# Attention block kernel: scale of M from its squares, filler products in the opening, probabilities times values as fp32 products

### Which function is being tuned?

```python
def reference(x, ctx_1024, Wq, bq, Wk, bk, Wv, bv, weight):     # x (16, 512, 256), ctx (16, 64, 256)
    h = layernorm(x)
    q, k, v = h @ Wq.T + bq, h @ Wk.T + bk, h @ Wv.T + bv
    att = softmax(where(causal, q @ k.T * 256 ** -0.5, min))
    x = x + att @ v
    h = layernorm(x)                                            # ctx is w1, v1 and w2 at once
    s = h @ ctx.T
    x = x + (gelu(s) * s) @ ctx
    h = layernorm(x) @ hadamard(256)
    scale = max(abs(h)) / 7                                     # per row, 4 bits
    hq = clip(round(h / scale), -8, 7) * scale
    wq = ternary(weight) * mean(abs(weight), axis=1)
    return x + hq @ wq.T
```

### What does the change do?

The scale of M comes from the sum of its squares (ScalarE, `Square` with an accumulator) in place of the largest magnitudes (VectorE); the high half of M is written by ScalarE. The bias product goes ahead of M, all four tiles of the first batch are normalised by VectorE, and filler products stand between the small products of the opening. The high half of the transposed input is written by both engines, one half each. The low half of the value weights moves from GpSimd to VectorE, with one pass of ScalarE less. The second batch's statistics are handled in two halves. The values and the transposed probabilities are each copied once in fp32, by either engine, and multiplied as fp32 products in place of three fp16 products. The order of several calls changes.

```diff
@@ -88,9 +82,9 @@
             b, first, n = UNITS[u]
             return score_bank(b, first + 1)[:, 0:n * C] if n == 2 else score_bank(b, first)[:, C:2 * C]
-        W_BANK, WF_BANK = bank(0, 3), bank(1, 3)
+        W_BANK, WF_BANK = bank(1, 0), bank(1, 3)
         M_PART = [bank(1, 1 + kc)[:, 0:C] for kc in range(KC)]
-        TOTAL = [bank(0, 2)[:, 0:1], bank(1, 0)[:, 0:1]]
+        TOTAL = [bank(0, 2)[:, 0:1], WF_BANK[:, 0:1]]
         wq_sb = sb("wq_sb", [P, KC, C], F32)
...
@@ -266,8 +260,8 @@
             x_half(0, 1)
             sp.wait_ge(ld_wq, 16)
             sp.wait_ge(ld_x[0][0], 16)
+            sp.dma_start(wvT_sb[:], wvT).then_inc(ld_wv, 16)
             sp.wait_ge(ld_x[0][1], 16)
-            sp.dma_start(wvT_sb[:], wvT).then_inc(ld_wv, 16)
             x_half(1, 0)
             x_half(1, 1)
             sp.dma_start(late_sb[:], late).then_inc(ld_late, 16)
...
@@ -350,8 +339,8 @@
             constants()
             input_rstd(0, slice(0, NH), 1)
             input_rstd(0, slice(NH, NT), 2)
-            value_weights_lo()
-            input_rstd(1, slice(0, NT), 3)
+            input_rstd(1, slice(0, NH), 3)
+            input_rstd(1, slice(NH, NT), 4)
             input_with_bias(0)
             unit_rstd(1, 0)
             input_with_bias(1)
@@ -376,11 +365,30 @@
         @block.scalar
         def _(act):
-            def input_hi(b):
-                for kc in range(KC):
+            def input_hi(b, halves):
+                for kc in halves:
                     act.wait_ge(xT_psum, KC * b + kc + 1)
                     nc.scalar.activation(xT_hi[b][:, kc, :], bank(b, kc)[:], ACT.Copy, scale=XN_UP)\
-                        .then_inc(xT_hi_ready, 1)
+                        .then_inc(xT_hi_ready[b][kc], 1)
+
+            def bias_norm():
+
+                act.wait_ge(w_psum, 1)
+                nc.scalar.activation(bias_sq[:], W_BANK[:, 0:KC], ACT.Square, scale=V_DOWN, accum_out=redw[:, 0:1])\
+                    .then_inc(w_norm, 1)
+
+            def m_norms():
+
+                for kc in range(KC):
+                    act.wait_ge(m_psum, kc + 1)
+                    nc.scalar.activation(wv_sq[:, kc, :], M_PART[kc], ACT.Square, scale=V_DOWN,
+                                         accum_out=redm[:, kc:kc + 1]).then_inc(m_norm, 1)
+
+            def m_high():
+                act.wait_ge(m_scale_ready, 1)
+                for kc in range(KC):
+                    nc.scalar.activation(m_hi[:, kc, :], M_PART[kc], ACT.Copy, scale=wsc[0][:, 0:1])\
+                        .then_inc(m_hi_ready, 1)
             def normalise_input(b, tiles, count):
                 act.wait_ge(shift0_ready, count)
@@ -397,7 +405,6 @@
             def value_weights_hi():
                 act.wait_ge(wv_scale_ready, 1)
                 nc.scalar.activation(wv_hi[:], wvT_sb[:], ACT.Copy, scale=wsc[1][:, 0:1]).then_inc(wv_hi_ready, 1)
-                nc.scalar.activation(wv_scaled[:], wvT_sb[:], ACT.Copy, scale=wsc[1][:, 0:1]).then_inc(wv_scaled_ready, 1)
             def weights_abs():
                 act.wait_ge(ld_wf, 16)
@@ -411,11 +418,10 @@
                     nc.scalar.activation(q_hi[b][:, mc, :], bank(b, 2 + mc)[:], ACT.Identity,
                                          bias=q_bias[:, mc:mc + 1]).then_inc(q_hi_ready, 1)
-            def value_hi(b):
-                for j in range(NH):
-                    act.wait_ge(v_psum, NH * b + j + 1)
-                    nc.scalar.activation(v_hi[b][:, 2 * j:2 * j + 2, :], bank(b, j)[:].rearrange("p (i c) -> p i c", i=2),
-                                         ACT.Copy, scale=V_SCALE).then_inc(v_hi_ready, 1)
+            def value_taken(b, j):
+                act.wait_ge(v_psum, NH * b + j + 1)
+                nc.scalar.activation(v_sb[b][:, 2 * j:2 * j + 2, :], bank(b, j)[:].rearrange("p (i c) -> p i c", i=2),
+                                     ACT.Copy).then_inc(v_ready[b][j], 1)
             def exps(b, tiles):
                 for i in tiles:
@@ -426,12 +432,12 @@
                                          bias=ebias[b][:, i:i + 1], scale=exp_scale[:, 0:1],
                                          accum_out=psums[b][:, i:i + 1]).then_inc(prob_ready, 1)
-            def prob_hi(b, tiles):
+            def prob_taken(b, tiles):
                 for i in tiles:
                     w = (i + 1) * P
                     act.wait_ge(pT_psum, NT * b + i + 1)
-                    nc.scalar.activation(pT_hi[b][:, i, 0:w], score_bank(b, i)[:, 0:w], ACT.Copy,
-                                         scale=P_SCALE).then_inc(pT_hi_ready, 1)
+                    nc.scalar.activation(pT[b][:, i, 0:w], score_bank(b, i)[:, 0:w], ACT.Copy)\
+                        .then_inc(pT_ready[b][i], 1)
             def normalise(u):
                 b = UNITS[u][0]
@@ -477,30 +483,32 @@
                                          scale=qs[u][:, j:j + 1]).then_inc(ffn_taken_ready[u], 1)
             act.dma_start(early_sb[:], early).then_inc(ld_early, 16)
-            normalise_input(0, (0, 1), 1)
+            bias_norm()
+            m_norms()
+            m_high()
             value_weights_norm()
-            input_hi(0)
+            input_hi(0, (0,))
             value_weights_hi()
             query_hi(0)
+            value_taken(0, 0)
             weights_abs()
-            value_hi(0)
-            normalise_input(1, (0, 1, 2, 3), 2)
+            normalise_input(1, (0, 1), 1)
+            normalise_input(1, (2, 3), 2)
             exps(0, (0, 1))
-            input_hi(1)
-            prob_hi(0, (0, 1))
+            input_hi(1, (0, 1))
+            prob_taken(0, (0, 1))
             exps(0, (2, 3))
             query_hi(1)
-            value_hi(1)
-            prob_hi(0, (2, 3))
+            value_taken(1, 0)
+            prob_taken(0, (2,))
             exps(1, (0, 1))
             normalise(0)
-            prob_hi(1, (0, 1))
+            prob_taken(1, (0, 1))
             exps(1, (2,))
             exps(1, (3,))
-            prob_hi(1, (2,))
+            prob_taken(1, (2,))
             normalised_taken(0)
             gelu(0)
-            prob_hi(1, (3,))
             normalise(1)
             normalised_taken(1)
             normalise(2)
@@ -603,31 +611,23 @@
                 dve.wait_ge(x3_ready, u + 1)
                 unit_stats(2, u, x3).then_inc(stats_ready[2], 1)
-            def rows_of_m(kc):
-
-                dve.wait_ge(m_psum, kc + 1)
-                nc.vector.tensor_reduce(redm[:, kc:kc + 1], M_PART[kc], AX.X, ALU.max,
-                                        apply_absolute_value=True).then_inc(m_absmax, 1)
-
-            def largest_bias():
-
-                dve.wait_ge(w_psum, 1)
-                link(nc.vector.tensor_reduce(redw[:], W_BANK[:, 0:KC], AX.X, ALU.max, apply_absolute_value=True))
-                nc.vector.tensor_scalar(redw_min[:], redw[:], G_MIN, None, ALU.max).then_inc(w_absmax, 1)
+            def least_norm():
+
+                dve.wait_ge(w_norm, 1)
+                nc.vector.tensor_scalar(redw_min[:], redw[:], NORM_MIN, None, ALU.max).then_inc(w_norm_min, 1)
             def m_scales():
                 dve.wait_ge(m_total, 1)
-                link(nc.vector.tensor_scalar(pw[0][:].bitcast(I32), TOTAL[0].bitcast(I32), EXPONENT, None,
-                                             ALU.bitwise_and))
-
-                link(nc.vector.tensor_scalar(wsc[0][:].bitcast(I32), pw[0][:].bitcast(I32), -1.0,
-                                             (254.0 + 7.0) * 2.0 ** 23, ALU.mult, ALU.add))
-
-            def m_high():
-                for kc in range(KC):
-                    nc.vector.tensor_scalar(m_hi[:, kc, :], M_PART[kc], wsc[0][:, 0:1], None, ALU.mult)\
-                        .then_inc(m_hi_ready, 1)
+                link(nc.vector.tensor_scalar(pw[0][:].bitcast(I32), TOTAL[0].bitcast(I32), 1, EXPONENT,
+                                             ALU.logical_shift_right, ALU.bitwise_and))
+
+                nc.vector.tensor_scalar(wsc[0][:].bitcast(I32), pw[0][:].bitcast(I32), -1.0, 189.0 * 2.0 ** 23,
+                                        ALU.mult, ALU.add).then_inc(m_scale_ready, 1)
+
+            def query_scales():
+
+                dve.wait_ge(m_scale_ready, 1)
                 nc.vector.tensor_scalar(q_bias[:], W_BANK[:, 0:KC], wsc[0][:, 0:1], X_SCALE, ALU.mult, ALU.mult)\
                     .then_inc(q_bias_ready, 1)
                 nc.vector.tensor_scalar(exp_scale[:], pw[0][:], S_EXP, None, ALU.mult)
...
@@ -661,9 +664,21 @@
                 nc.vector.scalar_tensor_tensor(tern_n[:], scale, -0.5, wfT_sb[:], ALU.mult, ALU.is_gt)\
                     .then_inc(tern_steps, 1)
+            def input_hi(b, halves):
+                for kc in halves:
+                    dve.wait_ge(xT_psum, KC * b + kc + 1)
+                    nc.vector.tensor_scalar(xT_hi[b][:, kc, :], bank(b, kc)[:], XN_UP, None, ALU.mult)\
+                        .then_inc(xT_hi_ready[b][kc], 1)
+
+            def value_weights_lo():
+
```

(147 more changed lines are left out.)

### What did one profiled run look like?

How to read it: one execution, slowest core, us unless ns; L and a number is a source line. 1 busy time by engine, 2 the same in 40 slices (tenths; PEclk the granted TensorE clock), 3 DMA queues, 4 the chain that set the end, 5 groups by cost and what they waited for, 6 DMA issues and landing times.

```text
span 74.3 us, 1199 instructions; the slowest of 8 cores (71.6 to 74.3 us)
## 1 busy us (share of the span) xinstructions
PE 60.5 (81%) x395; PEld 43.2 (58%) x395; DVE 57.2 (77%) x162; ACT 40.7 (55%) x87; POOL 27.1 (36%) x36
## 2 busy tenths in 40 slices
PE   3999446999999979999999999989999956272520
PEld 1348345333887654889579888778986724240200
DVE  4000988991757998798897999998999999999860
ACT  3300056724769578637299995771296925855500
POOL 2000430069800000008700127939819293288600
PEclk9999997555999999999999999999999999995555
DMA  0866094680000000000000000000000002100342
GB/s 2 252 99 234 13 298 144 185 290 0 0 9 0 0 0 0 0 4 0 4 0 9 0 0 0 0 0 0 0 0 0 9 0 82 60 0 0 141 182 100
DMA packets 2389, 3.93 MB, mean 53 GB/s; under 512 B 272, under 2 KB 656, under 8 KB 2384
## 3 DMA queue, kind: packets, MB, share of 16 engines
q1 hardware_dynamic: 2240, 3.80, 16.0%
q10 hardware_dynamic: 144, 0.07, 0.4%
HBM read 2.82 MB, written 1.05 MB: 52 GB/s over the span
## 4 chain that ended last, share of the span: by engine, by line
PE 42%; DVE 33%; DMA 8%; ACT 7%; issue 5%; SPq 1%
PE bank L862 36%; DMA x<-in_x 8%; DVE st L545 5%; DVE amax L752 3%; DVE x L726 3%; DVE sums L735 2%; DVE gated_h L720 2%; PE bank L986 2%; DVE rstd_q L750 2%; DVE qinv L759 2%; ACT L450 2%; DVE qs L754 2%; PE bank L916 2%; DVE st L594 1%; ACT qT L469 1%
## 5 line engine op out<-in xcount | busy, mean ns | idle before, releaser
L304 POOL TENSOR_TENSOR rstd<-var,mhalf 128x2 f32<-128x2 f32 (+1 forms) x10 | 6.5, 655 | 25.6 <-DVE var L593 21.2
L545 DVE BATCH_NORM_STATS2 st<-x 128x6 f32<-128x512 f32 x10 | 6.9, 694 | 5.7 <-DMA x<-in_x 5.7
L388 ACT ACTIVATE xn<-x,shift,rstd 128x256 f32<-128x256 f32 x6 | 3.2, 590 | 7.1 <-DVE shift L573 7.1
L425 ACT ACTIVATE prob<-bank,ebias,exp_scale 128x128 f32<-128x128 f32 (+3 forms) x8 | 4.9, 622 | 1.7 <-DVE ebias L691 1.5
L463 ACT ACTIVATE rounded<-bank,rnd,qinv 128x256 f32<-128x256 f32 x8 | 4.2, 565 | 2.5 <-DVE qinv L759 2.5
L869 PE MATMUL bank<-warm 128*128 128x512 bf16 x11 | 4.5, 596 | 1.2 <-DVE warm L549 1.2
L862 PE MATMUL bank<-v_hi,pT_hi 128*128 128x256 f16 x20 | 5.5, 273 | 0.0
L862 PE MATMUL bank<-v_lo,pT_hi 128*128 128x256 f16 x20 | 5.5, 273 | 0.0
L862 PE MATMUL bank<-v_hi,pT_lo 128*128 128x256 f16 x20 | 5.5, 272 | 0.0
L862 PE MATMUL bank<-late_sb,uT 128*128 128x128 f32 x32 | 4.7, 284 | 0.9 <-ACT uT L455 0.9
L298 POOL TENSOR_TENSOR rstd<-var,mhalf 128x2 f32<-128x2 f32 (+1 forms) x3 | 2.4, 809 | 7.6 <-DVE var L561 7.5
(11 more groups left out here) (122 smaller groups left out, 173.6 us busy)
## 6 DMA issues: line engine op xcount, KB each, us to landing
x<-in_x SPq DMA_DIRECT2D x4, 256.0 KB, 5.3
out_y<-yout SPq DMA_DIRECT2D x3, 256.0 KB, 2.1
wk_sb<-in_wk SPq DMA_DIRECT2D x1, 256.0 KB, 3.4
wq_sb<-in_wq SPq DMA_DIRECT2D x1, 256.0 KB, 4.0
wvT_sb<-in_wvT SPq DMA_DIRECT2D x1, 256.0 KB, 3.7
late_sb<-in_late SPq DMA_DIRECT2D x1, 256.0 KB, 5.9
wfT_sb<-in_wffnT SPq DMA_DIRECT2D x1, 256.0 KB, 6.1
cT_sb<-in_ctxT SPq DMA_DIRECT2D x1, 256.0 KB, 6.5
```

What stands on the lines that cost most here:

```text
L304: nc.gpsimd.tensor_tensor(rstd[k][u][:], var[k][u][:], mhalf[:, 0:UNITS[u][2]], ALU.pow)\
L388: nc.scalar.activation(xn0[b][:, i, :], xb[b][:, i, :], ACT.Identity, bias=shift0[b][:, i:i + 1], scale=rstd0[b][:, i:i + 1]).then_inc(xn0 ...
L425: nc.scalar.activation(prob[b][:, i, 0:w], score_bank(b, i)[:, 0:w], ACT.Exp, bias=ebias[b][:, i:i + 1], scale=exp_scale[:, 0:1], accum_ou ...
L545: return nc.vector.bn_stats(dst.rearrange("p i s -> p (i s)"), src[:, first:first + 2, :].rearrange("p i c -> p c i"))
```

### How fast was the old version?

| what | value |
|---|---|
| median of the runs | 75.72 us |
| the profiled execution's own time | 76.44 us |
| its span, first to last instruction, slowest core (core 3) | 74.3 us |
| spans of cores 0 to 7 | 71.6, 71.8, 72.3, 74.3, 72.2, 72.0, 72.6, 72.8 us |
| mean granted clock of cores 0 to 7 | 0.972, 0.907, 0.913, 0.902, 0.947, 0.972, 0.913, 0.916 |
| TensorE busy on core 3 | 60.5 us (81%) |
| VectorE busy | 57.2 us (77%) |
| ScalarE busy | 40.7 us (55%) |
| chain that ended last | PE 42%, DVE 33%, DMA 8%, ACT 7%, issue 5% |

### Faster or slower?

Run time went up by 2.1%.

The changed kernel takes 77.67 us (median of 4 runs, 77.58 to 77.84); the kernel before, with a fourth run from the same chip, 75.96 us (75.6 to 76.56). The ratio is 1.021, with a 95% interval from 1.012 to 1.029: slower, where 74.3 us and a range of 72.9 to 75.8 had been predicted. The kernel before was run again beside the experiments, where it took 76.12 us (beside the first four) and 76.08 us (beside the last two, on a second chip); the changed kernel was not.

The account below looks back on a forecast made before the run. The slowest core's clock fall in the opening and TensorE up to about 41 us were taken to bound it: 75.7 − 2.3 − 0.6 + 1.4 + 0.3 = 74.5, less perhaps 0.2: 74.3 us, range 72.9 to 75.8.

Parts of the forecast that it names:

- the fillers keep TensorE's clock in the opening: Opening, about 7.4 to 13 us: fillers close TensorE's idle gaps between small products, ahead of the clock's fall to 0.50.
- every core would behave like core 0 and the slowest would gain 2 to 2.7 us: First query product: core 3 at clock 0.50, core 0 at 1.00; spans 74.3 and 71.6 us, mostly from the clock.
- the sum: Whole kernel: 75.7 − 2.3 − 0.6 + 1.4 + 0.3 = 74.5, less perhaps 0.2 for shorter VectorE queues: 74.3 us.
- the query would start 0.6 us earlier: Opening: the new scale moves the m_hi copies off the path; query perhaps 0.6 us earlier, low halves may take part back.
- the fp32 products cost 1.4 us on the path and 0.3 behind it: Probability-value products: 0.11 us more for each of 20 steps; thirteen on TensorE's path, 1.4 us, seven overlapping VectorE, perhaps 0.3.
- the predicted 1.7: Probability-value steps: the fp32 products' added 1.7 us, from 1.4 on TensorE's path and perhaps 0.3 overlapping VectorE's work.
- The strongest way to the other side: Opening: clock still falls on some core, fp32 products' 1.7 us uncompensated but for the 0.6; not faster, 76.8 us.
- Slower by over 2%: Whole kernel: outcome given 0.07, against 0.46 for faster by over 2% and 0.47 for within 2%.

Follow-up runs that it names:

- the first four: Changed kernel with: M ahead of the bias, 76.97 us; three fp16 products, 76.61; both, 75.91; M ahead and later fillers left out, 77.95.
- the last two: Changed kernel with: thirteen first fillers for eleven, 76.47 us; M ahead of the bias and input statistics ahead of the bias's small operation, 76.31.

### Why was the prediction wrong?

The main cause of the slowdown is a pair of costs that together outweigh a real gain. The thin bias product, moved right behind the first fillers, leaves TensorE of one or two of the eight cores at half rate until about 10.2 us. And the fp32 products of probabilities and values take more of TensorE than three fp16 products. From medians: the rest of the change, its opening with the clock kept above all, is worth 1.2 us (75.96 for the kernel before, 74.79 for the changed kernel with fp16 products in runs without a late core). The late core costs 1.9 (76.66 in the other runs of the same kernel). The fp32 products cost 1.0 (77.67). The three add to the measured 1.7 us by construction, each being the step from one median to the next, and the kernel with fp16 products was measured beside runs of the kernel before that took 76.12 us.

**That the fillers keep TensorE's clock in the opening.** Right. In the kernel before, granted clocks of 0.50 to 0.91 stood on five of eight cores between 13.2 and 18.2 us; after, 1.00 on all. With M ahead of the bias and the later fillers taken out, 0.50 to 0.81 came back on all eight, and 1.0 us with it.

**That therefore every core would behave like core 0 and the slowest would gain 2 to 2.7 us.** This is the step that failed. It looked at the clock that falls and not at the clock that has yet to rise. At the start all cores run at half rate; in the kernel before the rate rose between 3.8 and 6.5 us, on all eight cores, while wide products kept TensorE at work. The change put the bias product, four fp32 products of one column (eight instructions in the trace), just there. On core 5 of the profile the bias product then took 1.71 us for 0.95, M 3.35 for 1.97, and the query started at 15.13 us where the other cores had 12.2 to 13.1. So the slowest core, instead of the 2.3 us less that the sum had for it, ended 1.5 us later (75.8 us of span for 74.3). The trace of the kernel before had the hint: its first fillers started 0.43 us apart on every core, half rate, where the granted clock read 1.00. That the order causes it was shown three times. With fp16 products and the bias first, seven of ten runs had a late core (a span of 74.3 us or more); with M first, on the same chip, none of four had. Thirteen first fillers in place of eleven took 76.47 us, and M ahead of the bias, with the input's statistics ahead of the bias's small operation, 76.31 us, both without a core whose span is near 75.8. Why it strikes one core and spares its neighbour in the same run was not tried, but the starts of the single products in the traces hint at it. In the two profiles with the bias right behind eleven fillers, no core rose between 6.5 and 10.2 us: fifteen rose by 6.43 us and one at 10.2. In the six profiles with M there or thirteen fillers, all 48 cores rose by 7.2 us, ten of them after 6.43. It looks as if the cores whose rise would have fallen into those last 0.8 us are the ones that missed it.

**That the query would start 0.6 us earlier.** Missed, by a smaller amount: it started 0.1 us later. On the seven cores with a timely rise it starts at 12.24 to 13.12 us, median 12.71, against a median of 12.57 before. VectorE normalises all four tiles only once M's scale is made, M itself comes 0.8 us later behind the bias, and each filler between the transposes adds its 0.22 us: on core 0 the last tile is normalised at 10.97 us and the transposes end near 11.7.

**That the fp32 products cost 1.4 us on the path and 0.3 behind it.** The mechanism was right and the size too high. Core 0, at full clock up to the tail in both kernels, lost 1.27 us in the three stretches from the first product of probabilities and values to VectorE's first gated product and 0.53 from there on, 1.80 in all; that this meets the predicted 1.7 is in part luck. Against fp16 products in the same new order it lost 0.86 and 0.43, 1.29 us, so 0.51 of the 1.80 is there without them; its cause was not tested by itself. As a price in time it is 1.0 us, once with the bias ahead of M and once with M ahead. With fp16 products in the new order a small operation of VectorE stretches to 1.03 us beside GpSimd's addition, TensorE waits for it, and the longer fp32 work has no such wait.

**The strongest way to the other side,** a clock that still falls on some core, at 76.8 us. It had the right engine and the wrong event: no core's clock fell in the opening; one or two rose late. It also came out 0.9 us short of the 77.67 measured, in part because it still counted 0.6 us of gain from the earlier query, which did not come. "Slower by over 2%" was given 7% where the opening's first 6 us, in which every core runs slow, had not been weighed.

### What carries over to other kernels?

Look at what stands behind fillers that warm up an engine, up to the time when the last core has reached full rate. In this kernel that was 7.2 us, where the first core had it at 3.8; with M or two more fillers ahead of the one-column products every profiled core had full rate by then, and with the one-column products at 5.0 to 5.9 us one core of sixteen waited until 10.2. So thin products are worth trying behind the first wide ones, with a margin for the core that rises last. With eight cores, judge an opening by the slowest of many runs, since a loss on one core in eight sets the time in all of them. And an operation at the head of an in-order queue ties everything behind it to its input: moving the producer moves the whole queue, as VectorE's statistics showed.

### What did the runs show of the hardware?

- At the program's start TensorE takes 0.43 us for 512 columns while the granted clock reads 1.00; the rise to 0.22 us does not show in that column. On core 5 of the changed kernel it came at about 10.2 us, 9.0 us after the first product, although TensorE counted as busy throughout. On the other 63 cores of the eight profiles it came between 3.8 and 7.2 us, as the starts of the single products show.
- Eight instructions of one-column fp32 products took 0.95 us at full rate and 1.71 at the low one. On core 5 of the changed kernel the rate did not rise during them, nor in the first 2.8 us of the 256-column products behind them; on core 5 of the kernel with thirteen fillers it rose some 0.5 us into the same one-column products.
- Beside a GpSimd addition of 2.35 us on 128x1024 elements a VectorE operation on two elements took 2.30 us (alone 0.15); as it was in the kernel before too (2.20 us on core 0), it is no part of the difference.

```profile
19.41 2.35 POOL L306 TENSOR_TENSOR xv<-x,late_sb 128x1024 f32<-128x1024 f32 x1
19.48 2.30 DVE L581 SCALAR_TENSOR_TENSOR shift<-st,rstd 128x2 f32<-128x2 f32 x1
```

The two lines are from the timeline of core 0 of the changed kernel.
